# Longer gram stretches and a later layer 3 in the TensorE order of a DLRM top tower

**Profiler page.** The page is one execution under the profiler, slowest core; times in us unless marked ns, Lnnn a source line. Parts: engine busy times, 40 slices in busy tenths (PEclk is TensorE's granted clock), DMA queues, the critical chain, the costliest instruction groups (busy, mean ns, idle before and its releaser), DMA issues.

```text
span 381.9 us, 9642 instructions
## 1 busy us (share of the span) xinstructions
PE 341.1 (89%) x3968; PEld 310.5 (81%) x3968; DVE 207.4 (54%) x156; ACT 164.5 (43%) x314; POOL 258.0 (68%) x278
## 2 busy tenths in 40 slices
PE   0556878895999999999999999999999999999996
PEld 0556777784879987998889977998789987998795
DVE  4999875550546633591656435583458354661122
ACT  1235455650346444544445525444354434644310
POOL 5777777777777777777777777777777777770000
PEclk9978699996999999999999999999999999999999
DMA  7995525962174314541264316531355114430230
GB/s 191 269 297 170 171 58 126 273 150 86 57 210 95 94 53 98 179 116 56 60 204 93 92 49 145 149 101 55 75 189 126 56 52 94 87 94 9 38 60 20
DMA packets 62754, 43.87 MB, mean 115 GB/s; under 512 B 51313, under 2 KB 55240, under 8 KB 61836
## 3 DMA queue, kind: packets, MB, share of 16 engines
q1 hardware_dynamic: 52468, 25.48, 26.8%
q0 software_dynamic: 8704, 17.84, 16.2%
q10 hardware_dynamic: 1560, 0.24, 0.4%
HBM read 37.78 MB, written 5.76 MB: 114 GB/s over the span
## 4 chain that ended last, share of the span: by engine, by line
PE 73%; DVE 8%; SPq 7%; DMA 7%; issue 3%; ACT 1%; ACTq 0%; DVEq 0%
PE p_sel L355 29%; PE p_gram L377 15%; PE p_mlp L398 10%; PE p_mlp L435 7%; PE p_turn L336 6%; PE p_mlp L392 4%; SPq L189 3%; DMA prods<-in_table 3%; DVE low L623 2%; DMA square<-prods 2%; DVE p_gram L614 2%; DVE onehot L643 2%; DVE h L653 2%; PE p_mlp L447 2%; DMA pairs<-square 1%
## 5 line engine op out<-in xcount | busy, mean ns | idle before, releaser
L308 POOL DMA_INDIRECT rows<-in_table,index x272 | 257.4, 946 | 84.6 <-issue 81.3
L643 DVE TENSOR_TENSOR onehot<-ids_all,p_rows 128x2048 fp32r<-128x2048 int32 x72 | 161.9, 2281 | 41.0 <-PE p_sel L355 36.4
L355 PE MATMUL p_sel<-onehot,high 125*128 125x256 f32 x576 | 148.8, 296 | 25.5 <-DVE low L623 23.8
L355 PE MATMUL p_sel<-onehot,low 125*128 125x256 f32 x576 | 144.8, 289 | 0.0
L355 PEld LDWEIGHTS p_sel<-onehot,high 125*128 125x128 f32 x576 | 113.4, 197 | 28.4 <-issue 27.6
L355 PEld LDWEIGHTS p_sel<-onehot,low 125*128 125x128 f32 x576 | 113.9, 198 | 0.0
L521 ACT ACTIVATE feats<-p_turn 128x512 f32<-128x512 f32 (+1 forms) x80 | 80.5, 1011 | 28.0 <-PE p_turn L336 26.8
L542 ACT ACTIVATE feats<-p_sel 128x128 f32<-128x128 f32 x144 | 47.2, 441 | 60.7 <-PE p_sel L355 60.7
L557 ACT ACTIVATE prods<-p_gram 118x416 f32<-118x416 f32 x64 | 33.4, 521 | 81.5 <-PE p_gram L377 75.3
L377 PEld LDWEIGHTS p_gram<-feats 128*54 128x54 f32 x2048 | 56.1, 131 | 15.1 <-issue 11.5
L377 PE MATMUL p_gram<-feats 128*54 128x52 f32 x2048 | 62.5, 216 | 1.7 <-ACT feats L521 1.7
(11 more groups left out here) (29 smaller groups left out, 81.0 us busy)
## 6 DMA issues: line engine op xcount, KB each, us to landing
ids_all<-in_ids_t SPq DMA_DIRECT2D x7, 1152.0 KB
square<-prods SPq DMA_DIRECT2D x62, 87.8 KB
rows<-in_table,index POOLq DMA_INDIRECT x272, 2.5
prods<-in_table SPq DMA_DIRECT2D x9, 448.0 KB
pairs<-square SPq DMA_DIRECT2D x14, 117.0 KB
dense<-in_x_t SPq DMA_DIRECT2D x1, 896.0 KB, 7.5
pairs<-square SPq DMA_DIRECT2D x7, 104.0 KB
wpairs<-in_w_pairs SPq DMA_DIRECT2D x1, 702.0 KB
```

The source lines that it names most:

```text
L308: pool.indirect_dma_start(out=rows[a][:, f, :], out_offset=None, in_=tables[f], in_offset=bass.IndirectOffsetOnAxis(ap=index[:, (2 * i + a ...
L355: mm = pe.matmul(p_sel[k % 2][:, 0:PAIR], part[k][0:VP, c, :], hot, start=(c == 0 and part is high), stop=(c == VC - 1 and part is low))
L643: nc.vector.tensor_tensor(onehot[k % RING][:, :, :], at, of, ALU.is_equal).then_inc(s_onehot, 1)
```

**Starting point.**

| | before |
|---|---|
| median of 3 runs (lowest to highest) | 384.32 us (381.09 to 384.75) |
| profiled execution, its time | 384.09 us |
| profiled execution, its span | 381.9 us |
| TensorE matmul busy | 341.1 us (89%) |
| GpSimd busy | 258.0 us (68%) |
| VectorE busy | 207.4 us (54%) |
| ScalarE busy | 164.5 us (43%) |
| share of the chain that ended last: PE | 73% |
| GpSimd gathers (L308), 272 of them | 257.4 us busy, 84.6 us idle before them, 81.3 of it "issue" |

**Task.**

```python
e = jnp.stack([tbl_0[ids[:, 0]], ..., tbl_25[ids[:, 25]]], axis=1)      # 2048 x 26 x 128
combined = jnp.concatenate([dense[:, None, :], e], axis=1)              # 2048 x 27 x 128
interactions = jnp.einsum('bfd,bgd->bfg', combined, combined)
z = jnp.concatenate([dense, interactions[:, _IU0, _IU1]], axis=1)       # upper triangle
h = jnp.concatenate([z, dense], axis=1)                                 # 2048 x 607
h = jnp.maximum(h @ W_top1 + b_top1, 0.0)                               # 512
h = jnp.maximum(h @ W_top2 + b_top2, 0.0)                               # 256
y = h @ W_top3                                                          # 2048 x 1
```

**Patch.** TensorE's order within a pair is changed. The four gram blocks of the previous pair's second tile, which stood as block, select, block, turn, two blocks, now run one after the other behind the first turn. The four of the current pair's first tile, which each stood behind one block of layer 1, run two and two. Layer 3 moves from the end of a pair to behind the long gram stretch of the next one, ahead of the first select. ScalarE's copies follow that order. On VectorE the two comparisons between the relus of layer 1 move from behind the second and fourth relu to behind the first and third, and the copy of layer 3's result moves behind the comparison that follows.

```diff
--- before.py
+++ after.py
@@ -459,11 +459,10 @@
                         for k in selections(q, first, second):
                             select(i, k, first, second)
                     turn(i, 0, q, first)
-                    if q < 2 and not (first or second):
-                        gram(i - 1, 1, range(NH * q, NH * q + (NH + 1) // 2))
-                        if q == 0:
-                            select(i, 0)
-                        gram(i - 1, 1, range(NH * q + (NH + 1) // 2, NH * q + NH))
+                    if q == 0 and not (first or second):
+                        gram(i - 1, 1, range(NG))
+                        layer3(i - 2, both)
+                        select(i, 0)
                     for k in selections(q, first, second) if not first else ():
                         select(i, k, first, second)
 
@@ -474,16 +473,15 @@
                 for q in range(NQ):
                     turn(i, 1, q, first)
                     if q < 2:
-                        for m in range(2 * q, 2 * q + 2):
-                            if not first:
-                                layer1(i - 1, m, first=second)
-                            gram(i, 0, range(NH * m // 2, NH * (m + 1) // 2))
+                        if not first:
+                            layer1(i - 1, 2 * q, first=second)
+                        gram(i, 0, range(NH * q, NH * q + NH))
+                        if not first:
+                            layer1(i - 1, 2 * q + 1, first=second)
                     if first and q < EARLY:
                         select(1, q, second=True)
                     if q in (2, 3) and not first:
                         layer2(i - 1, both, (q - 2,))
-                    if q == NQ - 1 and not (first or last):
-                        layer3(i - 1, both)
 
             pe.wait_ge(s_ident, 1)
             pair(0, first=True)
@@ -571,13 +569,12 @@
                                 high_bits(k + 2)
                             keep_selected(i, k, first)
                     keep(i, 0, q, first)
-                    if not (first or second) and q < 2:
-                        keep_prods(i - 1, 1, range(NH * q, NH * q + NH))
+                    if not (first or second) and q == 0:
+                        keep_prods(i - 1, 1, range(NG))
+                        keep_selected(i, 0)
                     if second and q == 0:
                         for k in range(EARLY):
                             keep_selected(i, k)
-                    if q == 1 and not (first or second):
-                        keep_selected(i, 0)
                     for k in selections(q, first, second) if not first else ():
                         keep_selected(i, k, first)
                 keep_dense(i, 1)
@@ -682,14 +679,14 @@
                              .then_inc(s_wdense, 1)
                 for m in range(M1):
                     relu1(i - 1, own, m)
-                    if m % 2 == 1 and not last:
+                    if m % 2 == 0 and not last:
                         make_onehot(i + 1, 1 - b, m // 2)
                 for m in range(M2):
                     relu2(i - 1, own, m)
-                result(i - 1, 2 * (i - 1), own)
                 if not last:
                     for k in range(M1 // 2, RING):
                         make_onehot(i + 1, 1 - b, k)
+                result(i - 1, 2 * (i - 1), own)
 
             for k in range(RING):
                 make_onehot(1, 1, k)
```

**Predicted.** TensorE was taken to bound the kernel. Short stretches removed (-6.0 us), layer 3's wait lost (-2.8), relu waits (+3.4) and ScalarE's lateness (+2.1) summed to -3.3 us: 381.0 us, between 377.5 and 384.5.

**Effect.** Change in run time: -1.2%.

The median of ten runs is 376.96 us (374.59 to 382.68) against 384.53 us (378.63 to 387.56) for the kernel before, measured beside it. The ratio is 0.9884, 95% interval 0.9826 to 0.9942; applied to the 384.32 us before, that is 379.9 us. The medians stand further apart than the ratio says because it leaves out the slow runs of both kernels. A second set gave 378.04 us against 381.98 us, ratio 0.9896, 0.9849 to 0.9942.

The account below looks back on a forecast made before the run.

Parts of the forecast that it names:

- Two-and-two gram stretches beside layer 1: Beside layer 1: 14 short gram stretches removed, 0.26 us saved each, against 14 new relu waits totalling +3.4 us.
- One long stretch behind the first turn: Beside the selections: 12 short gram stretches removed, taken to save 0.2 us each.
- Layer 3 behind the next pair's gram: Layer 3 loses its 0.47 us wait for layer 2's second relu, -2.8 us; third gram bank waits 0.35 us, +2.1 us.
- The comparisons on VectorE: On VectorE, the moved comparisons have over 1 us of slack and cost nothing.
- The gathers: GpSimd's gathers take 42.8 us a pair but run over 10 us ahead, so a faster TensorE meets no late rows.
- The way to the slower side: ScalarE's backlog and the relu each hold TensorE 0.4 us longer, 20 times, giving 389 us; chance of slower 0.10.

**Why the prediction was right, and where its terms were not.**

The main cause of the gain is that a pair takes 41.36 us of TensorE in place of 42.00 us, six times: 3.8 us. By the runs that took the change apart, the gram of the previous pair's second tile in one stretch gives 0.57 us of this a pair and the later layer 3 gives 0.31 us, while the gram blocks two and two beside layer 1 cost 0.24 us. In pair 1 only the part beside layer 1 changes, and there the changed kernel is 0.23 us slower, which leaves 3.6 us. The traces give nearly the same: from layer 2 in pair 1 to the end of the span the changed kernel is 274.96 - 271.05 = 3.91 us shorter, and with the 0.23 us of pair 1 taken off, 3.7 us. The two timed ratios, 0.9884 and 0.9896 of 384.3 us, say 4.5 and 4.0 us, with intervals that hold 3.7 us.

The forecast was 3.3 us, 381.0 us in a range of 377.5 to 384.5 us; by the ratio the time is 379.9 us. The median of the measured set itself, 376.96 us, stands just under the range, beside a median of 384.53 us for the kernel before. The likeliest single outcome was given as a change within 1%, with 0.43 for a faster kernel; the measured 1.0 to 1.2% has an interval that reaches to either side of that line.

The path was right: TensorE bounds the kernel, short gram stretches cost time, and new waits take part of the gain back. The sizes were not. A pair was forecast to gain 0.04 + 0.4 + 0.12 = 0.56 us, and it gained -0.24 + 0.57 + 0.31 = 0.64 us. That the totals agree so well is luck, since the first term had the wrong sign, the second was too small by three tenths and the third by more than half:

- **Two-and-two gram stretches beside layer 1.** The forecast took 0.26 us for each stretch removed there, 0.52 us a pair, against two relu waits of 0.24 us: a gain of 0.04 us. In truth this part costs 0.24 us a pair: alone in the kernel before it raised the period from 42.00 to 42.24 us, and taken out of the full change it lowered it from 41.36 to 41.13 us. The waits were sized right: the stretch between the end of layer 1's block 1 and the pair pass of block 2 grew by 0.25 us without its gram, and the one from layer 2's first block to its second grew from 2.40 to 2.66 us. The saving was mis-sized. Of the 0.26 us, 0.20 us were the slow dense pass (the first two matmuls of a layer-1 block, 0.63 us behind a gram and 0.43 us elsewhere), and the number of grams followed by a dense pass did not change: two before, two after. Only the gram's own start was saved, 4 x 0.94 - 2 x 1.74 = 0.28 us for two stretches.
- **One long stretch behind the first turn.** Forecast 0.4 us a pair, measured 0.57 us (42.24 to 41.67 us, of which up to 0.02 us belong to VectorE's comparisons; the new place of its copy of layer 3's result, part of the same step, was not tried alone). The chains show where: the gram itself 3.62 to 3.39 us, the turn behind it 0.59 to 0.44 us, and the two selections behind it 4.03 to 3.83 us. The turn and the selections took longer directly behind a gram, and the gram took longer in short stretches.
- **Layer 3 behind the next pair's gram.** Forecast a wait of 0.47 us less and one of 0.35 us more, 0.12 us together; measured 0.31 us (41.67 to 41.36 us). The kind was right: with layer 3 gone from between the last turn and the gram, ScalarE is late. The place was wrong: not the third gram bank waits for an eviction, but the first gram matmul for the copy of the last turn, 0.34 us. That this is so close to 0.35 us is luck. The rest of the gain is shorter work: layer 3 takes 0.98 us in place of 1.05, the selection behind it 2.02 in place of 2.11.
- **The comparisons on VectorE.** Forecast to cost nothing; with them put back the period was 41.38 us against 41.36. They do nothing here.
- **The gathers.** Forecast to set nothing, with TensorE some microseconds faster. GpSimd waited 1.2 us for TensorE in all, before and after, and TensorE never for a gather. But their lead shrank. GpSimd starts the gathers of a pair about every 42.45 us in both kernels, and TensorE's pair now takes 41.36 us. For the first turn of the last pair the gathers ended at 306.03 us and the turn began at 320.39 us in the kernel before, 14.4 us later; in the changed kernel it was 305.50 and 310.98 us, 5.5 us later. The rows have to land as well, which takes 2.5 us in the median.
- **The way to the slower side**, two backlogs of 0.4 us at twenty places, did not come about: the new waits were 0.25 us and 0.34 us.

The profiled run shows 8.6 us, of which 4.9 us are no work of the change. Up to the wait for the first products the instructions of both kernels are the same, yet layer 1's first pair pass could start at 87.54 us with the change and at 89.77 us before it, 2.2 us later; and from there to layer 2's second block the kernel before took 17.17 us where it takes 14.21 us in every later pair, because TensorE's clock fell; the changed kernel took 14.71 us there, against 14.44 us in later pairs. So 2.2 us from the earlier start and 2.7 us from the clock make up the 4.9. Here are the busy times and the granted clock (the column before the last two) of the kernel before, from 85 to 94 us (start and end, us, the busy time of PE, PEld, DVE, ACT and POOL, the clock, the DMA share and GB/s):

```profile
85.00:88.00 3.00, 0.16 (x1) 0.00 (x0) 0.00 (x0) 1.12 (x2) 2.14 (x3) 1.00 0.40 121
88.00:91.00 3.00, 1.23 (x3) 1.05 (x4) 0.00 (x0) 0.00 (x0) 2.39 (x3) 0.62 0.35 108
91.00:94.00 3.00, 3.00 (x34) 2.17 (x35) 0.48 (x1) 0.00 (x0) 2.09 (x4) 0.50 0.16 44
```

and of the full change in its second run, from 88 us on:

```profile
88.00:91.00 3.00, 1.95 (x5) 1.58 (x6) 0.00 (x0) 0.00 (x0) 2.30 (x3) 0.67 0.25 77
91.00:94.00 3.00, 3.00 (x68) 2.29 (x67) 1.98 (x2) 0.52 (x1) 2.18 (x3) 0.76 0.17 46
```

TensorE stood still, and its clock then went from 1.00 (2.4 GHz) to 0.50 (1.2 GHz) for a few microseconds. In its first run the full change waited only 2.6 us and kept 1.00; in its second it waited 3.9 us and lost clock. The prediction had no term for this. It varies from run to run of one and the same kernel. A gain of 8.6 us would be a ratio of 0.977, and both timed intervals, 0.9826 to 0.9942 and 0.9849 to 0.9942, leave that out. The Trainium skill, in "TensorE: Matmul & The Clock Gate", under "What's actually happening", says that the throttled clock is the default and activity releases it, with 1.2 and 2.4 GHz as the two states; the trace of the kernel before agrees, with 0.50 after the stand and 1.00 again from 97 us on.

For the time lost between a gram and other work the Trainium skill has a rule, in "TensorEngine Tiling (Array Packing)", under "Key Properties": changing the tiling mode drains TensorE. The gram is the only work here that uses half-width column tiles, and the traces agree in kind: a dense pass takes 0.63 us behind a gram and 0.43 us behind a turn, and a gram block of its own 0.94 us against 0.85 us in the run of four (3.39 us). That the drain is the cause was not isolated.

**What to carry to other kernels.**

Count the transitions before and after a reordering, each kind by itself, and not the stretches: merging two grams around a layer-1 block left as many passages from a gram to a dense pass as there were, and took away the cover of a relu. The best of the orders tried here leaves that part out: with one gram block behind each block of layer 1, and the rest of the change kept, a pair takes 41.13 us in place of 41.36 us, though the time of whole launches did not show it (ratio 0.988 against 0.9896). Work moved out of the space between a producer and its reader's engine, like layer 3 here, uncovers the next wait; look at which engine becomes free last at the new seam. Look too at the engine that did not bound the kernel before: here the gathers need 42.45 us a pair, so each pair by which TensorE is faster eats into their lead. And where a kernel has a steady period, read it from the trace: the period repeated to 0.02 us and told apart parts of 0.2 us a pair that the times of whole launches, spread over 8 us, could not.

**What the runs showed of the hardware.**

Instructions that are the same in all eight traces let TensorE wait between 1.1 and 4.6 us for the first products to come back from DRAM. In the two traces with waits of 4.4 and 4.6 us the mean granted clock of the 6 us behind the wait was 0.53 and 0.52. In four traces, with waits of 2.4 (layer 3 put back at the end of a pair), 2.7 (comparisons put back), 3.4 and 3.9 us, it was 0.72; but after a wait of 2.6 us, and after the one of 1.1 us, it was 1.00. The wait alone doesn't decide it. The stretch from layer 1's first pair pass to layer 2's second block took 0.3 us longer than in later pairs in the two traces at 1.00, 1.8 to 1.9 us longer in the four at 0.72, and 2.9 to 3.0 us longer in the two others. In the kernel before that was 17.17 - 14.21 = 2.96 us, against the 3.7 us that the whole change gains.

For TensorE in these traces, all at full clock: a gram block of 32 matmuls took 0.94 us by itself and 0.85 us in a run of four, two selections took 4.03 us behind a gram and 3.83 us behind a turn, and between the end of ScalarE's copy and the first gram matmul that needs it there were 0.33 us.
